# Moved loads, evacuations and PSUM banks in a fused attention and feed-forward kernel

**Trace summary.** The page is one execution under the profiler, slowest core; times in us unless marked ns, Lnnn a source line. Parts: engine busy times, 40 slices in busy tenths (PEclk is TensorE's granted clock), DMA queues, the critical chain, the costliest instruction groups (busy, mean ns, idle before and its releaser), DMA issues.

```text
span 2552.4 us, 31762 instructions; the slowest of 8 cores (2550.6 to 2552.4 us)
## 1 busy us (share of the span) xinstructions
PE 2510.9 (98%) x12176; PEld 1169.8 (46%) x12184; DVE 981.0 (38%) x1118; ACT 435.6 (17%) x590; POOL 216.5 (8%) x414
## 2 busy tenths in 40 slices
PE   6999999999999999999999999999999999999999
PEld 4665444444444444444444444444444444444444
DVE  4650534333333334333336322243333353333354
ACT  5761011111111111111110011111111111111100
POOL 2010000000000000000000000000000000000000
PEclk9999999999999999999999999999999999999999
DMA  9443356865555555455559944345555455555584
GB/s 215 132 93 53 55 86 108 170 156 95 85 89 91 83 85 93 79 90 91 83 91 191 164 72 77 63 70 91 83 86 96 78 89 91 83 91 87 87 140 116
DMA packets 73329, 253.91 MB, mean 99 GB/s; under 512 B 8160, under 2 KB 8416, under 8 KB 72928
## 3 DMA queue, kind: packets, MB, share of 16 engines
q0 software_dynamic: 58784, 213.95, 50.4%
q1 hardware_dynamic: 14400, 37.94, 5.4%
HBM read 430.13 MB, written 18.87 MB: 176 GB/s over the span
## 4 chain that ended last, share of the span: by engine, by line
PE 96%; DVE 2%; issue 1%; ACT 1%; DMA 1%; POOL 0%; DVEq 0%; ACTq 0%; POOLq 0%
PE ps L728 68%; PE ps L691 17%; PE ps L633 3%; PE ps L608 2%; PE ps L592 2%; PE ps L711 2%; PE ps L652 1%; DVE blk L1095 1%; PE ps L578 1%; DMA blk<-wk_rows 1%; PE ps L564 0%; DVE blk L997 0%; ACT blk L849 0%; DVE blk L1017 0%; DVE tb L1171 0%
## 5 line engine op out<-in xcount | busy, mean ns | idle before, releaser
L728 PE MATMUL ps<-blk,ring 128*128 128x512 f16 x8064 | 1745.2, 379 | 10.9 <-DVE blk L1136 2.5
L728 PEld LDWEIGHTS ps<-blk,ring 128*128 128x128 f16 x8064 | 789.3, 98 | 966.8 <-issue 19.3
L691 PE MATMUL ps<-blk,ring 128*128 128x512 f16 x2048 | 443.7, 379 | 2.0 <-DVE blk L1136 1.0
L691 PEld LDWEIGHTS ps<-blk,ring 128*128 128x128 f16 x2048 | 200.2, 98 | 244.1 <-issue 2.9
L465 POOL DMA_DIRECT2D ring<-h_t x256 | 135.2, 528 | 1462.0 <-PE ps L728 1242.2
L1214 DVE TENSOR_TENSOR tb<-ps,ta 128x512 f32<-128x512 f32 x72 | 49.8, 691 | 412.0 <-PE ps L728 412.0
L1223 DVE TENSOR_TENSOR ring<-ring 128x2048 f16<-128x2048 f16 x72 | 88.2, 1225 | 183.6 <-PE ps L728 183.6
L912 ACT ACTIVATE blk<-ps,cst 128x512 f16<-128x512 f32 x64 | 44.0, 687 | 549.3 <-PE ps L728 549.3
L1171 DVE TENSOR_TENSOR tb<-ps,tb 128x512 f32<-128x512 f32 x72 | 49.8, 692 | 190.0 <-PE ps L728 190.0
L1095 DVE TENSOR_TENSOR blk<-blk 128x2048 f16<-128x2048 f16 x96 | 113.8, 1220 | 6.6 <-ACT blk L912 3.7
L1109 DVE SCALAR_TENSOR_TENSOR blk<-ps,cst,tb 128x1024 f16<-128x1024 f32 x32 | 41.1, 1284 | 168.4 <-PE ps L691 168.4
(11 more groups left out here) (99 smaller groups left out, 1036.7 us busy)
## 6 DMA issues: line engine op xcount, KB each, us to landing
ring<-h_t POOLq DMA_DIRECT2D x256, 512.0 KB, 6.1
ring<-w_t POOLq DMA_DIRECT2D x96, 512.0 KB, 7.6
blk<-x_tm POOLq DMA_DIRECT2D x20, 512.0 KB, 7.0
blk<-x_fm SPq DMA_DIRECT2D x16, 512.0 KB, 8.9
part_fm<-blk SPq DMA_DIRECT2D x16, 512.0 KB, 7.8
blk<-part_fm SPq DMA_DIRECT2D x32, 256.0 KB, 16.5
out_fm<-blk SPq DMA_DIRECT2D x32, 256.0 KB, 9.2
ring<-x_tm POOLq DMA_DIRECT2D x12, 512.0 KB, 6.3
```

Source lines behind the costliest of these rows:

```text
L691: m = pe.matmul(p[h], w[:, kc * 256 + jo * 128:kc * 256 + (jo + 1) * 128], rows(xn, kc)[:, h * 512:(h + 1) * 512], start=(kc == 0), stop=( ...
L728: m = pe.matmul(bank(k, G), w[:, kc * 128:(kc + 1) * 128], chunk(OPERAND[layer][k], kc), start=(first and kc == 0), stop=(kc == 15), skip_ ...
```

**Starting point.**

| | us |
|---|---|
| time, median of 3 runs | 2554.22 (2553.78 to 2554.49) |
| profiled execution, time | 2553.97 |
| its span, slowest core | 2552.4 |
| TensorE busy | 2510.9 (98%) |
| VectorE busy | 981.0 (38%) |
| ScalarE busy | 435.6 (17%) |
| GpSimd busy (issues the loads) | 216.5 (8%) |
| TensorE busy in the first 64 us | 43.62 |
| TensorE busy from 64 to 256 us | 189.35 |
| TensorE busy from 256 to 320 us | 62.75 |
| TensorE busy from 500 to 620 us | 117.46 |

**Reference program.**

```python
def attention(xn):                       # xn = layernorm(x), x: (4, 4096, 1024)
    q, k, v = split(xn @ Wqkv + bqkv, 3)
    q, k = q / norm(q), k / norm(k)
    kv = sum(k * v, axis=-2, keepdims=True)      # one row for each sequence
    return (q * kv) @ Wout + bout
def ffn(xn):                             # 1024 -> 4096 -> 4096 -> 4096 -> 1024
    h = silu(xn @ w1.T * s1) * (xn @ w2.T * s2)
    h = gelu(h @ h1.T * sh1)
    h = gelu(h @ h2.T * sh2)
    return h @ w3.T * s3
out = x + attention(xn) + ffn(xn)
```

**Modification.** The last four rows of U are made one after the other in banks of their own and copied by VectorE. The loads of x go two chunks further ahead, and more of them stand among the query weights. VectorE measures chunks one pair sooner and scales them later. The Gram rows take equal segments of at most 449 columns, without pieces of one column. The biases' column is summed by VectorE (add_bias_row, bias_products) and not by TensorE. The projection starts at unit 7 of the gate layer instead of 8; w1, w2 and wo use other PSUM banks; the sums T2 to T4 of the last quarter move into the first group; and the second tile's first gate unit runs ahead of the first tile's last two products. In core:

```diff
-KV_ORDER = [6, 0, 7, 1, 5, 2, 8, 4, 3]
+KV_ORDER = [6, 0, 7, 1, 5, 8, 2, 4, 3]
-WO_FROM = 8
+WO_FROM = 7
-def row_width(i):
-    return (DC - i) * 128 + 1
+def gate_pairs(t, n):
+    first = ((1, 2), (3, 0), (2, 3), (1, 2)) if t == 0 else ((2, 3), (0, 1), (3, 0))
+    if n < len(first):
+        return first[n]
+    return (2, 3) if n % 2 else (0, 1)
...
+    use(("U", 0, 3), 0, 1)
     use(("tr", 0, 0), 6)
+    use(("U", 0, 4), 3, 4)
     use(("tr", 0, 1), 7)
-    for i, banks in zip(UROWS[4:], ((0, 1), (3, 4), (5,), (2,))):
-        use(("U", 0, i), *banks)
+    use(("U", 0, 5), 5)
+    use(("U", 0, 6), 2)
...
-        for kind in ("Y", "Z") if j else ("Y",):
-            use((kind, 0, j), *pair((2, 3, 1)[n % 3]))
+        for kind in () if j == DC else ("Y", "Z") if j else ("Y",):
+            use((kind, 0, j), *pair((2, 1, 3)[n % 3]))
...
-            use(("w1", t, n), *pair((1, 2, 3, 0)[(2 * n) % 4]))
-            use(("w2", t, n), *pair((1, 2, 3, 0)[(2 * n + 1) % 4]))
+            a, b = gate_pairs(t, n)
+            use(("w1", t, n), *pair(a))
+            use(("w2", t, n), *pair(b))
...
-                use(("wo", 0, m), *pair((1, 2, 3, 0)[m % 4]))
-                use(("wo", 0, m + 1), *pair((1, 2, 3, 0)[(m + 1) % 4]))
+                use(("wo", 0, m), *pair(0))
+                use(("wo", 0, m + 1), *pair(1))
... GpSimd, the loads
-            for g in range(2, 8):
+            for g in range(2, 10):
                 load_tokens(g)
...
-                    load_tokens(8 + n)
+                    for g in ((10, 11), (12, 13), (), (14, 15))[n]:
+                        load_tokens(g)
... TensorE, gram_row
-                    for lo in range(0, width, 512):
-                        hi = min(lo + 512, width)
-                        m = pe.matmul(out[:, lo:hi], xt[g][:, i * 128:(i + 1) * 128],
-                                      xt[g][:, i * 128 + lo:i * 128 + hi], start=(g == 0), stop=(g == NCH - 1))
+                    for b, out in enumerate(halves(("row", 0, i))):
+                        lo = i * 128 + b * seg
+                        m = pe.matmul(out[:, 0:seg], xt[g][:, i * 128:(i + 1) * 128], xt[g][:, lo:lo + seg],
+                                      start=(g == 0), stop=(g == NCH - 1))
... TensorE, group
                 if g == NG - 1:
+                    if t == 0:
+                        gate_tile(1, 0)
                     finish(G)
... TensorE, order
             rows_of_u(UROWS[:4])
+            rows_of_u([3])
             transpose(0)
+            rows_of_u([4])
             transpose(1)
-            rows_of_u(UROWS[4:])
+            rows_of_u([5])
+            rows_of_u([6])
... ScalarE, order
             for i in UROWS[:4]:
                 take_urow(i)
+            inverse_deviation(1)
+            normalise(2)
+            normalise(3)
             take_transposed(0)
             take_transposed(1)
-            for i in UROWS[4:]:
-                take_urow(i)
-            for m in range(1, LEAD):
-                inverse_deviation(m)
-                normalise(2 * m)
-                normalise(2 * m + 1)
+            inverse_deviation(2)
+            normalise(4)
+            normalise(5)
... VectorE
+            def take_urow(i):
+                n, banks = UROWS.index(i) + 1, urow_banks(i)
+                seg = urow_width(i) // banks
+                ve.wait_ge(s_uu, n)
+                src = area(("U", 0, i)).rearrange("p (b c) -> p b c", b=banks)
+                ve.tensor_scalar(urow[i].rearrange("p (b c) -> p b c", b=banks), src[:, :, 0:seg], 2.0, None,
+                                 ALU.mult).then_inc(s_v2, 1)
+                ve.wait_ge(s_v2, n - 4)
+                ve.tensor_copy(urow[i][:, 0:128], src[:, 0, 0:128]).then_inc(s_v, 1)
+            def add_bias_row(n):
+                i = ROWS[n]
...
+                ve.wait_ge(s_mrow, n + 1)
+                end = (DC - i) * 128
+                ve.tensor_copy(rcol[:, i:i + 1], mrow[i][:, end:end + 1]).then_inc(s_rc, 1)
+                ve.wait_ge(s_rc, n + 1)
+                for b, w in enumerate((slot(RING.at[("v", 0, i // 2)])[:, i % 2 * 1024:(i % 2 + 1) * 1024], wk[i])):
...
+                        ve.wait_ge(s_bs[b], n + 1 - b)
+                        ve.scalar_tensor_tensor(bsum[b], w, rcol[:, i:i + 1], bsum[b],
+                                                ALU.mult, ALU.add).then_inc(s_bs[b], 1)
+            def bias_products():
+                m = KV_ORDER.index(DC)
+                a, b = pbuf[m % 2]
...
+                ve.tensor_tensor(a, bsum[0], bias[:, 0:1024], ALU.mult).then_inc(s_be, 1)
+                ve.tensor_tensor(b, bsum[1], bias[:, 1024:2048], ALU.mult).then_inc(s_be, 1)
+                ve.wait_ge(s_be, 2)
+                ve.tensor_tensor(a, a, b, ALU.add).then_inc(s_p, 1)
... VectorE, gate
-                        for m in range(1, 5):
+                        for m in range(1, 2 if j == 15 else 5):
                             t_sum(m, t, 0, sums[j])
... VectorE, group
                 ve.tensor_tensor(s1, a21, a22, ALU.add).then_inc(s_S[1], 1)
+                if g == 0:
+                    t_sum(2, t, 0, 3)
...
                 ve.tensor_tensor(a11, s1, a11, ALU.subtract).then_inc(s_S[2], 1)
+                if g == 0:
+                    t_sum(3, t, 0, 3)
+                    t_sum(4, t, 0, 3)
... VectorE, order
-            for m in range(LEAD):
+            for m in range(LEAD + 1):
                 for g in (2 * m, 2 * m + 1):
                     measure(g)
                     aggregate(g)
-                shift(m)
+                if m == 2:
+                    for i in UROWS[4:]:
+                        take_urow(i)
+                if m < LEAD:
+                    shift(m)
...
-                if ahead < NCH // 2:
-                    measure(2 * ahead)
-                    measure(2 * ahead + 1)
-                    aggregate(2 * ahead)
-                    aggregate(2 * ahead + 1)
                 key_norm(2 * m)
...
-                if m:
-                    scale_chunk(2 * m - 2)
-                    scale_chunk(2 * m - 1)
...
+                for g in range(scaled, min(2 * m, max(3 * m - 9, 0))):
+                    scale_chunk(g)
+                scaled = min(2 * m, max(3 * m - 9, 0))
+                if ahead + 1 < NCH // 2:
+                    measure(2 * ahead + 2)
+                    measure(2 * ahead + 3)
+                    aggregate(2 * ahead + 2)
+                    aggregate(2 * ahead + 3)
...
-            for m in range(len(KV_ORDER)):
-                column_products(m)
+            for n in range(DC - 1):
+                add_bias_row(n)
+            for m, j in enumerate(KV_ORDER):
+                if m == 2:
+                    add_bias_row(DC - 1)
+                if j == DC:
+                    bias_products()
+                else:
+                    column_products(m)
```

More of the change, by code:

```diff
@@ L35 @@
 ROWS = [5, 1, 0, 2, 3, 4, 6, 7]
-KV_ORDER = [6, 0, 7, 1, 5, 2, 8, 4, 3]
+KV_ORDER = [6, 0, 7, 1, 5, 8, 2, 4, 3]
+KV_PAIRS = [j for j in KV_ORDER if 0 < j < 8]
 LAYER_GROUPS = [16, 16, 4]
@@ L81, in ring_order @@
             ring.add(("w2", t, u))
-            if t == 0 and u >= WO_FROM:
+            if t == 0 and WO_FROM <= u < WO_FROM + 8:
                 ring.add(("wo",) + divmod(u - WO_FROM, 4))
@@ L157, in psum_order @@
     for m, j in enumerate(KV_ORDER):
-        for kind in ("Y", "Z") if j else ("Y",):
-            use((kind, 0, j), *pair((2, 3, 1)[n % 3]))
+        for kind in () if j == DC else ("Y", "Z") if j else ("Y",):
+            use((kind, 0, j), *pair((2, 1, 3)[n % 3]))
             n += 1
-        if m == 1:
+        if m == 2:
             use(("kv", 0, 0), 0, 1)
@@ L164, in psum_order @@
         for n in range(HC):
-            use(("w1", t, n), *pair((1, 2, 3, 0)[(2 * n) % 4]))
-            use(("w2", t, n), *pair((1, 2, 3, 0)[(2 * n + 1) % 4]))
-            if t == 0 and n % 2 and n // 2 >= WO_FROM:
+            a, b = gate_pairs(t, n)
+            use(("w1", t, n), *pair(a))
+            use(("w2", t, n), *pair(b))
+            if t == 0 and n % 2 and WO_FROM <= n // 2 < WO_FROM + 8:
                 m = n - 1 - 2 * WO_FROM
-                use(("wo", 0, m), *pair((1, 2, 3, 0)[m % 4]))
-                use(("wo", 0, m + 1), *pair((1, 2, 3, 0)[(m + 1) % 4]))
+                use(("wo", 0, m), *pair(0))
+                use(("wo", 0, m + 1), *pair(1))
         use(("st", t, 0), 0, 1)
@@ L260, in build_program @@
         bk_sq = small[:, 218:219]
-        rsum_h = at(57088, 2)[:, 0:1]
+        rcol = small[:, 220:228]
+        bsum = [at(49952, 1024), at(50976, 1024)]
         mrow = {}
@@ L265, in build_program @@
         for i in range(DC):
-            mrow[i] = at(lo, row_width(i))
-            lo += row_width(i) + 1
+            mrow[i] = at(lo, urow_width(i))
+            lo += urow_width(i)
         pbuf = [[at(45856 + (2 * j + n) * 1024, 1024) for n in range(2)] for j in range(2)]
@@ L319, in build_program @@
```

(111 more changed lines are left out.)

**Estimate beforehand.** TensorE, busy 2510.9 of the 2552.4 us span, was taken to bound the kernel. Start 8, Gram rows 2, sums 5.5 and tile borders 8 make 23.5 us off 2554.2, so 2531 us; 8 times in 10 between 2523 and 2541.

**After the run.** New time over old: 0.9918, so faster.

In the kernel after, the slowest core takes 2533.0 to 2533.5 us over three runs; the ratio to the kernel before is 0.9918, 95% interval 0.9898 to 0.9937, that is 20.9 us less. The profiled execution took 2533.04 us.

The account below looks back on a forecast made before the run.

Parts of the forecast that it names:

- The start: From the beginning to the ninth chunk's keys: VectorE and ScalarE set the pace; freeing rows of U and later scaling save 8 us.
- The Gram rows: In the 416 Gram products: without one-column pieces, 32 x 4238 columns at 0.42 ns take 57.1 us, 2 us less.
- The column sums: In the sums before the gate: the biases' column leaves TensorE, 34 products or 7.3 us, of which 5.5 counted as gain.
- The tile borders: At the tile borders: TensorE waits of 2.5, 2.4, 1.0 and 1.9 us shrink; of some 9 us, 8 go.
- The strongest way to the other side: Gram rows and column sums: VectorE falls behind, some 3 us for each of eight columns, loads delay chunks: 2562 us; slower: 0.02.

**Why the prediction was right, and where its terms were off.**

The forecast was 2531 us, 23.5 less; measured were 20.9 less. The main cause is the one it named: TensorE runs almost without a break from the chunks to the end (busy 98% of the span before, 99% after), so what is taken off its path anywhere shortens the whole. Put alone into the kernel before, the start's part (rows of U, loads, VectorE's order) gave 7.4 us, the equal Gram segments with the biases' column on VectorE 6.1, and the gate's part (banks, projection a unit sooner, T2 to T4 later, the second tile's first gate unit early) 7.9; their sum, 21.4, is the whole change's 20.9 within the spread of the runs, so what one part gains is not given back in another.

- The start, forecast 8 us less by the ninth chunk: that chunk came 7.0 us sooner (68.55 to 61.54) and the first Gram row 6.6. The pace came about as forecast: with the late rows of U copied by VectorE, chunks scaled later and x loaded further ahead, eight chunks take 22.6 us instead of 26.4. These moves were only tried together, so what each is worth stays open. What was missed is that the last row of U still passes through VectorE after TensorE is done with it: 3.24 us of wait, and on six of eight cores a fall of the granted clock behind it, to 0.58 for 4 us on the slowest (window, us, busy us, granted clock, share and rate of the transfers):

```profile
40.00:44.00 4.00, 4.00 (x27) 0.58 1.06 250
```

  From the first chunk's keys to the ninth's the two cores without the fall took 21.0 us (37.65 to 58.66 and 37.85 to 58.86), the slowest 22.6. The time is that of the slowest core, so the fall counts in full. It is not new: the kernel before shows such falls on all its cores between 41 and 56 us, so the forecast left out a price that was already there.

- The Gram rows, forecast 2 us, gave 1.0: 416 products took 58.19 us where they had taken 59.22. The 64 pieces of one column are gone, each of which held up the next product's start by 28 ns in the trace of before (1.8 us in all), but the number of products did not change, only their widths. The failing step took 0.42 ns per column from products of 512 columns and applied it to narrower ones; the 32 x 4238 columns of after cost 0.43 ns each. By their starts in the trace, the products of 130 to 449 columns follow each other after 57 to 191 ns, 2.6 to 4.4 ns more than their columns take at 2.4 GHz: every product has some ns beside its columns, which weigh more the narrower it is. By the Trainium skill ("TensorE: Matmul & The Clock Gate", section "Wait — 56ns, not 53.3ns?") a product takes about 2.5 ns beside its columns at 2.4 GHz; as an estimate by that page, 416 products of these widths would take about 57.5 us; the trace shows 58.19, a little more, and decides.

- The column sums, forecast 5.5 of the 7.3 us of TensorE's work removed, gave 4.9. VectorE's pace took back 2.4 us: TensorE's waits for it there rose from 1.1 to 3.5 us, 1.0 of them in front of the first gate product, as forecast in kind.

- The tile borders, forecast 8 us, gave 8.4, but out of other terms; that the two are so near is luck. The forecast counted waits alone, and no new ones. Waits of 9.7 us went, and 4.5 us of new ones came: three of 1.0 us for the projection's additions, and two of 0.7 us for S1, the first group's sum of weights. The balance of 5.2 us would have missed the measured time of the stretch by over 3 us; that much came from the granted clock, which before fell behind the waits of 2.54 and 2.43 us and lost 1.7 us each time. The cores of three kernels with the gate of before and the same waits (before itself, with the start's part alone, and with the segments and the biases' column alone) separate the two terms, because the falls did not come on all of them. From the first gate product to the end the five cores with neither fall took 2257.1 to 2257.7 us, the eleven with one 2258.8 to 2259.3, the eight with both 2260.3 to 2260.9; after, without falls, all eight took 2252.0 to 2252.2. So the waits are worth about 5 us and each fall about 1.7, and the slowest core of before met both. With T2 to T4 of the last quarter put back ahead of S1, and nothing else undone, S1 came 3.8 us later at each border, TensorE's waits grew by 7.6 us and the time by 11.2: the waits and the clock behind them, not the waits alone.

- The new waits at the projection are VectorE's order at work. Where a quarter's sums T1 to T4 are due, they stand between the gate's operation and the projection's addition; the chain of after shows them in order of time (start, us, what):

```profile
432.09 1.29 DVE blk L1164
...
433.48 1.24 DVE blk L1150
...
437.28 1.22 DVE blk L1150
438.50 1.21 DVE blk L1191
...
439.84 13.99 PE ps L691 x64
```

The addition (L1191) frees a bank that the next gate unit needs, and TensorE waits 1.0 us for it. With the old banks this order cost 1.0 us once in the gate layer; with the new ones, where the projection keeps to two pairs of banks that every second gate unit uses too, it costs it three times, also where the gate's part stands alone in the kernel before. Whether the addition set ahead of the sums would take these waits away was not tried.

- The strongest way to the other side, VectorE falling behind in the Gram rows and by some 3 us for each of eight columns in the sums, and early loads holding up the chunks, did not come: TensorE waited nowhere in the Gram rows, 3.5 us in all in the column sums, and for no load after the four parts of the key weights.

**What to carry to other kernels.**

On an engine that is busy 98% of the span, cut the account into stages by the first product of each on the slowest core, and check the stages against the waits: where they differ, look at the granted clock before looking for another cause. Here a wait of 2.4 us on TensorE cost 4 us on the cores where the clock fell behind it, and waits of 1 us cost 1, so it can be worth more to break up the longest wait than to remove as many microseconds of short ones. When work moves from TensorE to an engine beside it, count what the neighbour takes back in the stage where TensorE's remaining work no longer covers it: here 2.4 of 7.3 us.

**What was not expected of the hardware.**

The granted clock fell behind some waits and not behind others of the same length. In the kernel before, it fell on seven of eight cores behind the wait of 2.5 us, and on two of eight behind that of 2.4 us; in the two kernels that have the same waits there, with the start's part or the biases' column alone, on four and six behind the first and on four and four behind the second. Behind waits of 4.5 us it fell on eight of eight, twice. From the ninth chunk's keys on, it fell on no core behind waits of 1.9 us and less. So cores with the same program, and the same waits, differ by up to 3.8 us in the stretch from the first gate product to the end (2257.1 and 2260.9 us), and in two of these three kernels the slowest core is one that met both falls. What decides on which cores a wait of 2.5 us costs the clock stays open.
